# Top-2 expert choice on VectorE: MAX8 and MATCH_REPLACE replaced by pairwise comparisons and a rank

## The chip, the cores and the metric

The kernel runs on one core of a Trainium2 chip. The metric is the device time of one execution in microseconds; three executions are shown, and one of them was profiled.

## What is computed

The input x has 16 sequences of 1024 rows of 256 elements (float32). The reference, cut to what matters:

```python
def attn(x):                       # B, L = 16, 1024; 16 heads of 16
    q, k, v = heads(x @ Wq.T + bq), heads(x @ Wk.T + bk), heads(x @ Wv.T + bv)
    qk = einsum('bhld,bhrd->bhlr', q, k) / 4 + einsum('bhld,lrd->bhlr', q, rel_emb[r - l + 511])
    return merge(softmax(qk) @ v) @ Wo.T + bo

def ffn(x):                        # E, R, K = 6, 16, 2
    base_out = x @ base_W.T + base_b
    shared_out = (x @ shared_A.T) @ shared_B.T
    gate = softmax(x @ router_W.T + router_b)              # 6 per row
    topk_w, topk_i = top_k(gate, K)
    sparse_w = sum(one_hot(topk_i, E) * topk_w[..., None], axis=-2)
    sparse_w = sparse_w / (sum(sparse_w) + 1e-6)
    routed_outs = einsum('bser,eor->bseo', einsum('bsi,eri->bser', x, routed_A), routed_B)
    return base_out + shared_out + einsum('bseo,bse->bso', routed_outs, sparse_w)

x = x + layernorm(attn(layernorm(x)))
x = x + layernorm(ffn(layernorm(x)))
```

The change concerns `sparse_w`: of the 6 gates of a row the two largest are kept and the others set to 0.

## The kernel before

The 16384 rows are 128 tiles of 128 rows; a tile is the queries of one block of attention. Each tile goes through NG = 16 steps: 4 pairs of key blocks (`jp`) by 4 groups of 32 queries (`k`). Step g computes the scores of 32 queries and 16 heads against 256 keys. All engines run the same list of 16 steps in their own order of instructions, tied by semaphores; the loop over tiles is unrolled six times. In one pass over tile t the kernel does the attention of tile t (`att`), the projections of a tile of the next sequence (`proj`), the end of attention of tile t-1 (`a`) and the feed-forward part of tile t-2 (`b`). 126 passes have both `att` and `b`.

TensorE, in step g: the first half of the scores (L678, L684); `transpose_max` (L692), which waits for `s_rmax`, the maxima of step g-1; the second half of the scores; then the large products (`wide`: PV at L711 for k = 1 and 2, `transpose_parts` at L718 for k = 3, projections at k = 0) and the small ones (`mixed`); last `shift` (L701), which subtracts the maximum and waits for `s_nm`. Where `mixed` and `wide` come in which order is decided here; in steps 6 and 7 the large product comes behind the wait for `s_nmr`:

```python
wide_first = k == 1 or g in (0, 8)
if wide_first:
    wide(t, n, g, att, proj, a)
if old:
    pe.wait_ge(s_nmr, t * NG + g)
read = mixed(t, g, att, a, b)
if not wide_first:
    wide(t, n, g, att, proj, a)
```

VectorE, in step g: `spread(g-1)`, that is the reduction `nm` (L991, waits for `transpose_max`, raises `s_nmr`), a drain, and the product `nmm` (L994, raises `s_nm`); `maxima(g)`, that is `r` (L982, waits for the scores of step g, raises `s_rmax`); and `side(g)`, small work that belongs to other parts. Work of `side(g)` therefore stands between the maxima of step g and the `nm` of step g's result. `side(5)`, `side(6)` and `side(7)` hold the softmax of the router and the choice of the two experts.

GpSimd has a list of its own for each tile: among others the products of the partial results (`wp`, `osum`, L596 to L606), then for the projections `qkb` (L610) and `split` (L563 and L565), which writes a float32 tile as two float16 tiles, `qkh` and `qkl`, 128x512 elements; then, released by ScalarE's copies, `oT` and others; and the masks `rm` (L550), three instructions for each group of queries. `dve.drain()` and `pool.drain()` hold an engine's next instruction back until the ones before it have finished.

Of the kernel before, what the change touches and what calls it, by code (L numbers as in the profile page):

```python
# [12 lines left out]
E, R = 6, 16  # L13
P = 128
# [30 lines left out]
def sandwich_kernel(nc, x, wqT, bq, wkT, bk, wvT, bv, woT, bo, relT, baseT, base_b,  # L45
                    shAT, shBT, roAT, roBT, rtT, rtb, out):
    f32, f16 = mybir.dt.float32, mybir.dt.float16
    ALU = mybir.AluOpType
    ACT = mybir.ActivationFunctionType
    AX = mybir.AxisListType  # L50
# [8 lines left out]
    with ctx:  # L59
        def sb(name, shape, dt=f32):  # L60
            return ctx.enter_context(nc.sbuf_tensor(name, shape, dt))
# [7 lines left out]
        pick = sb("pick", [P, H // 2, P], f16)  # L69
        mask_h = sb("mask_h", [H, 2, IW], f16)  # L70
        mask_r = sb("mask_r", [P, RN], f16)
        mhalf = sb("mhalf", [P, 1])
        eps = sb("eps", [P, 1])
        one = sb("one", [P, 1])
# [87 lines left out]
        eg = sb("eg", [P, E])  # L162
        gsum = sb("gsum", [P, 1])
        rg = sb("rg", [P, 1])
        gate = sb("gate", [P, 8])
        order = sb("order", [P, 8])
        best = sb("best", [P, 8])
        rest = sb("rest", [P, 8])
        sw = sb("sw", [P, E])
        ssum = sb("ssum", [P, 1])  # L170
        ssume = sb("ssume", [P, 1])
# [334 lines left out]
        def _(pool):  # L506
            g = nc.gpsimd
# [3 lines left out]
            g.memset(mask_h[:, :, :], 1.0)  # L511
            g.memset(qm[:, :, :, :], 0.0)
            g.memset(mask_r[:, :], 1.0)
            g.memset(gate[:, :], -1.0)
            g.memset(best[:, :], -2.0)
            g.memset(mhalf[:, :], -0.5)
            g.memset(eps[:, :], EPS)
            g.memset(one[:, :], 1.0)
# [6 lines left out]
            def keep(v, op, base, pattern, mult):  # L525
                g.affine_select(out=v, in_=v, compare_op=op, fill=0.0, base=base, pattern=pattern,
                                channel_multiplier=mult)
# [11 lines left out]
            for (q, n), c in zip(RUNS, RCOL):  # L539
                lo = q * half - c // 3 * P  # L540
                keep(mask_r[:, c:c + n], ALU.is_ge, -lo, [[-half, n]], 1)
                pool.drain()
                keep(mask_r[:, c:c + n], ALU.is_ge, lo + half - 1, [[half, n]], -1)
            pool.drain().then_inc(s_cpool, 1)

            def mask(i):
# [393 lines left out]
        def _(dve):  # L940
            v = nc.vector
            def stats(st, mv, src):
                v.bn_stats(st[:, :], src)
                dve.drain()  # L944
                return v.bn_aggr(mv[:, :], st[:, :])  # L945

            def normal(dst, src, mv, rs):
                return v.tensor_scalar(dst, src, mv[:, 0:1], rs[:, 0:1], ALU.subtract, ALU.mult)  # L948
# [48 lines left out]
            def side(g, t, n, proj, a, b):  # L997

                if g == 1 and a:

                    dve.wait_ge(s_nmt, t * NJP)
                    v.tensor_reduce(nmin[:, :], nmt[:, :, :].rearrange("p j h -> p h j"), axis=AX.X,
                                    op=ALU.min)
                    dve.drain()
                    v.tensor_tensor(dm[:, :, :], nmin[:, :].rearrange("p (a h) -> p a h", a=1)
                                    .to_broadcast((P, NJP, H)), nmt[:, :, :], ALU.subtract).then_inc(s_dm, 1)
                if g == 2 and proj:

                    dve.wait_ge(s_x, (n + 1) * 16)
                    stats(st0, mv0, xin[:, :]).then_inc(s_mv0, 1)  # L1010
                if g == 3 and proj:
                    dve.wait_ge(s_rs0, n + 2)
                    dve.wait_ge(s_xTp, n + 1)
                    normal(xn[:, :], xin[:, :], mv0, rs0).then_inc(s_xn, 1)
                if g == 4 and b:
                    dve.wait_ge(s_hf, t - 1)
                    v.tensor_tensor(lg[:, :], hf[:, NA:NH], b_rt[:, :], ALU.add)
                    dve.drain()
                    v.tensor_reduce(nlm[:, :], lg[:, :], axis=AX.X, op=ALU.max, negate=True).then_inc(s_lg, 1)
                if g == 5 and b:  # L1020

                    dve.wait_ge(s_eg, t - 1)
                    v.reciprocal(rg[:, :], gsum[:, :])
                    dve.drain()
                    v.tensor_scalar(gate[:, 0:E], eg[:, :], rg[:, 0:1], None, ALU.mult)
                    dve.drain()
                    v.max(order[:, :], gate[:, :])
                if g == 6 and b:
                    dve.drain()
                    v.tensor_copy(best[:, 0:2], order[:, 0:2])  # L1030
                    dve.drain()
                    v.match_replace(rest[:, :], best[:, :], gate[:, :], 0.0)
                if g == 7 and a:
                    dve.wait_ge(s_osum, t)
                    v.reciprocal(rden[:, :], osum[:, :, 16])
                    dve.drain()
                    v.tensor_tensor(o[:, :, :], osum[:, :, 0:HD], rden[:, :].rearrange("p (h a) -> p h a", a=1)
                                    .to_broadcast((P, H, HD)), ALU.mult).then_inc(s_o, 1)
                if g == 7 and b:

                    dve.drain()
                    v.tensor_tensor(sw[:, :], gate[:, 0:E], rest[:, 0:E], ALU.subtract)
                    v.tensor_copy(hw[:, 0:R], hf[:, 0:R])
                if g == 8 and b:

                    dve.drain()
                    v.tensor_reduce(ssum[:, :], sw[:, :], axis=AX.X, op=ALU.add)
                    dve.drain()
                    v.tensor_scalar(ssume[:, :], ssum[:, :], 1e-6, None, ALU.add)
                if g == 9 and b:  # L1050
                    dve.drain()
                    v.reciprocal(rss[:, :], ssume[:, :])
                    dve.drain()
                    v.tensor_scalar(swn[:, :], sw[:, :], rss[:, 0:1], None, ALU.mult)
                    dve.drain()
                    v.tensor_tensor(hw[:, R:NA].rearrange("p (e r) -> p e r", r=R),
                                    hf[:, R:NA].rearrange("p (e r) -> p e r", r=R),
                                    swn[:, :].rearrange("p (e a) -> p e a", a=1).to_broadcast((P, E, R)),
                                    ALU.mult).then_inc(s_hw, 1)
                if g == 12 and a:  # L1060
                    dve.wait_ge(s_y, t)
                    stats(st1, mv1, y[:, :]).then_inc(s_mv1, 1)
                if g == 13 and b:
                    dve.wait_ge(s_y2, t - 1)
                    stats(st3, mv3, y2[:, :]).then_inc(s_mv3, 1)
                if g == 13 and a:
                    dve.wait_ge(s_rs1, t)
                    normal(yn[:, :], y[:, :], mv1, rs1).then_inc(s_yn, 1)
                if g == 14 and a:
                    dve.wait_ge(s_x1, t)  # L1070
                    stats(st2, mv2, x1[:, :]).then_inc(s_mv2, 1)
                if g == 14 and b:
                    dve.wait_ge(s_rs3, t - 1)
                    normal(y2n[:, :], y2[:, :], mv3, rs3).then_inc(s_y2n, 1)
                if g == 15 and a:
                    dve.wait_ge(s_rs2, t)
                    normal(xn1[:, :], x1[:, :], mv2, rs2).then_inc(s_xn1, 1)

            def tile(t, n, att, proj, a, b, ph=None):
                for g in range(NG):  # L1080

                    if a if g == 0 else att:
                        spread((g - 1) % NG, t * NG + g)
                    if att:
                        maxima(buffer(ph, g), t * NG + g + 1)
                    side(g, t, n, proj, a, b)
# [35 lines left out]
```

## Time and profile before

| | |
|---|---|
| time, median of 3 runs | 6092.84 us (6083.94 to 6094.3) |
| the profiled execution | 6094.3 us, span 6089.5 us |
| TensorE busy | 5848.4 us, 96% |
| VectorE busy | 4896.7 us, 80% |
| GpSimd busy | 3361.1 us, 55% |
| ScalarE busy | 3139.4 us, 52% |
| granted TensorE clock, mean | 0.986 |

The span goes from the first to the last instruction of the profiled execution. A busy share is a mean over the whole span and says nothing of the order in which engines wait for each other; for that one reads the chain of work that ended last and the timeline. The ends of matmuls in the timeline are modelled: a group's printed duration reaches beyond the start of the group behind it.

### The profile page before, as it was taken

What the parts mean: (1) busy time and instruction counts of PE and PEld (TensorE: products, weight loads), DVE (VectorE), ACT (ScalarE), POOL (GpSimd) and SP (SyncE); (2) the same over time, 40 slices, a digit from 0 to 9 for tenths busy, and PEclk for the clock granted to TensorE, in tenths of its full rate; (3) what the DMA queues carried; (4) which work ended last, traced back from release to release, by engine and by line L of the source; (5) the groups of instructions that cost most, each with busy time, mean ns of one, the idle gap of its engine ahead of it and who ended that gap; (6) DMA issues with size and microseconds to landing.
All of it is one profiled execution on the core that took longest, in us unless ns stands there. A gap on an engine that the chain in (4) does not pass through costs nothing.

```text
span 6089.5 us, 379534 instructions
## 1 busy us (share of the span) xinstructions
PE 5848.4 (96%) x161792; PEld 5428.5 (89%) x161792; DVE 4896.7 (80%) x10161; ACT 3139.4 (52%) x5145; POOL 3361.1 (55%) x5226
## 2 busy tenths in 40 slices
PE   3999999999999999999999999999999999999997
PEld 2999999999899999999999999999999999999896
DVE  2788888888788888888888888888888888888886
ACT  1555555555555555555555555555555555555554
POOL 4455555555555555555555555555555555555555
PEclk6999999999999999999999999999999999999998
DMA  4434343343433334343343433434343343433432
GB/s 109 96 84 111 93 108 88 92 111 86 110 94 96 96 92 112 84 106 100 81 116 93 106 90 95 105 90 112 89 102 94 93 105 89 107 95 86 113 92 52
DMA packets 1461395, 589.60 MB, mean 97 GB/s; under 512 B 1127504, under 2 KB 1425472, under 8 KB 1459696
## 3 DMA queue, kind: packets, MB, share of 16 engines
q1 hardware_dynamic: 1459696, 565.02, 37.5%
q8 instruction: 1302, 21.33, 1.5%
q14 instruction: 397, 3.25, 0.2%
HBM read 476.43 MB, written 89.78 MB: 93 GB/s over the span
## 4 chain that ended last, share of the span: by engine, by line
PE 83%; DVE 9%; issue 5%; DVEq 2%; POOLq 1%; POOL 0%; SPq 0%; ACT 0%; DMA 0%
PE sc L684 21%; PE pw L711 15%; PE sc L701 15%; PE sc L678 14%; PE pm L732 5%; PE pw L732 4%; PE pm L692 4%; PE pw L718 3%; DVE r L982 3%; DVE xn L948 2%; DVE y2n L948 1%; DVEq L993 1%; DVE nmm L994 1%; PE pm L745 1%; DVEq L944 1%
## 5 line engine op out<-in xcount | busy, mean ns | idle before, releaser
L982 DVE TRANSPOSE_TENSOR_REDUCE r<-sc 128x32 f16<-128x1024 f32 x2048 | 2543.3, 1242 | 91.0 <-PE sc L684 71.5
L867 ACT ACTIVATE prob<-sc 128x1024 f32<-128x1024 f32 x2048 | 2098.3, 1025 | 215.6 <-PE sc L701 163.8
L684 PE MATMUL sc<-rm,tw 128*128 128x48 f16 (+1 forms) x49152 | 2152.4, 195 | 34.9 <-issue 34.1
L684 PEld LDWEIGHTS sc<-rm,tw 128*128 128x128 f16 x49152 | 1758.2, 100 | 39.6 <-issue 39.1
L678 PE MATMUL sc<-qm,ks 96*128 96x64 f16 x32768 | 1639.7, 193 | 43.8 <-DMA ks<-qk_s 27.3
L678 PEld LDWEIGHTS sc<-qm,ks 96*128 96x128 f16 x32768 | 1302.2, 98 | 50.2 <-issue 47.5
L701 PE MATMUL sc<-nmm,pick 128*128 128x64 f16 x32768 | 1300.6, 193 | 29.1 <-DVE nmm L994 22.2
L701 PEld LDWEIGHTS sc<-nmm,pick 128*128 128x128 f16 x32768 | 1147.2, 98 | 166.8 <-issue 108.5
L991 DVE TENSOR_REDUCE nm<-pm 16x32 f16<-16x256 f32 x2048 | 837.7, 409 | 563.1 <-PE pm L692 553.2
L711 PE MATMUL pw<-prob,vs 128*32 128x128 f32 x32768 | 1111.2, 276 | 11.0 <-issue 2.1
L711 PEld LDWEIGHTS pw<-prob,vs 128*32 128x32 f32 x32768 | 838.8, 110 | 83.7 <-issue 10.4
L550 POOL TENSOR_TENSOR rm<-raw,mask_r 128x192 f16<-128x192 f16 (+1 forms) x1545 | 887.5, 604 | 33.5 <-DMA raw<-qk_s 21.9
L994 DVE TENSOR_TENSOR nmm<-nm,mask_h 16x64 f16<-16x64 f16 x2048 | 620.9, 303 | 188.9
L859 ACT ACTIVATE ot<-pw 128x512 f32<-128x512 f32 x512 | 305.9, 597 | 585.2 <-PE pw L711 585.2
L692 PE MATMUL pm<-ident,r 128*128 128x128 f16 x4096 | 569.3, 221 | 0.6 <-DVE r L982 0.6
L563 POOL TENSOR_TENSOR oT<-oT,one 128x256 f16<-128x256 f32 x128 | 78.5, 613 | 785.0 <-ACT oT L859 785.0
L859 ACT ACTIVATE nmt<-pm 128x16 f32<-128x16 f32 x512 | 94.3, 184 | 750.1 <-PE pm L745 750.1
L596 POOL TENSOR_TENSOR wp<-parts,wst 128x1088 f32<-128x1088 f32 x128 | 273.8, 2139 | 172.6 <-ACT parts L859 172.6
L557 POOL TENSOR_TENSOR ve<-mv,eps 128x1 f32<-128x1 f32 x521 | 114.9, 221 | 417.6 <-DVE mv L945 417.4
L859 ACT ACTIVATE parts<-pw 128x272 f32<-128x272 f32 x512 | 203.5, 398 | 263.6 <-PE pw L718 256.9
L718 PE MATMUL pw<-ident,ot 128*128 128x128 f32 x2048 | 323.0, 280 | 6.7
L559 POOL TENSOR_TENSOR rs<-ve,mhalf 128x1 f32<-128x1 f32 x521 | 286.7, 550 | 76.7 <-issue 2.8
(128 smaller groups left out, 5636.7 us busy)
## 6 DMA issues: line engine op xcount, KB each, us to landing
raw<-qk_s SPq DMA_DIRECT2D x3096, 64.0 KB, 3.0
tw<-tw_s SPq DMA_DIRECT2D x512, 288.0 KB, 3.7
v_s<-vpad SPq DMA_DIRECT2D x136, 256.0 KB, 3.3
vs<-v_s SPq DMA_DIRECT2D x64, 512.0 KB, 4.3
qm<-qk_s SPq DMA_DIRECT2D x774, 32.0 KB, 2.1
ks<-qk_s SPq DMA_DIRECT2D x384, 64.0 KB, 3.3
xin<-x SPq DMA_DIRECT2D x138, 128.0 KB, 3.6
qk_s<-qkh SPq DMA_DIRECT2D x272, 64.0 KB, 2.9
```

The lines of the kernel that those rows point to most:

```text
L550: last = g.tensor_tensor(rm[:, i, :, c * H:(c + n) * H].rearrange("p m (h e) -> p m h e", e=n), src[:, :, :, q:q + n], mask_r[:, c:c + n]. ...
L678: last = mm(bank[:, 2 * h * IW:(2 * h + 2) * IW], ks[:, h, j:j + P], qm[:, qb, 2 * h:2 * h + 2, i * IW:(i + 1) * IW], start=(h == 0), stop ...
L684: last = mm(out3[:, :, OCT * m + q:OCT * m + q + n], tw[:, s, jp, u:u + P], rm[:, i, m, r * H:(r + n) * H].rearrange("p (h e) -> p h e", e=n),
L692: last = mm(p_max[:, c * P:(c + 1) * P], r1[:, c * H:c * H + P], ident16[:, :], start=True, stop=True)
L701: last = mm(pairs[:, :, h, :], pick[:, h, :], nmm[:, :, :], start=False, stop=True, skip_group_check=True)
L711: last = mm(pw[32 * q:32 * q + 32, col * P:(col + 1) * P], vs[:, 2 * jp + c, h, :], prob[:, jp % 2, c, h, :], start=(c == 0), stop=(c == 1))
L732: last = mm(dst, lhs, rhs, start=(m == 0), stop=(m == len(steps) - 1))
L859: return A(dst, src, ACT.Copy)
L867: A(prob[:, jp % 2, :, :, i * IW:(i + 1) * IW], sc[:, 2 * buf:2 * buf + 2, :].rearrange("p c (h i) -> p c h i", i=IW), ACT.Exp).then_inc(s ...
L982: v.tensor_reduce(r1[:, 0:2 * H], sc[:, 2 * buf:2 * buf + 2, :].rearrange("p c (h i) -> p (c h) i", i=IW), axis=AX.X, op=ALU.max, apply_tr ...
L991: v.tensor_reduce(part, p_max[0:H, :].rearrange("h (q i) -> h i q", i=IW), axis=AX.X, op=ALU.max, negate=True).then_inc(s_nmr, 1)
L994: v.tensor_tensor(nmm[0:H, :, :], part.rearrange("h (a i) -> h a i", a=1) .to_broadcast((H, 2, IW)), mask_h[:, :, :], ALU.mult).then_inc(s ...
```

## The change

In place of taking the sorted gates with MAX8, copying the first two, and replacing these two in the gates by 0 with MATCH_VALUE_LOAD and MATCH_REPLACE (so that gates minus rest is left), the new code counts for each expert how many gates are larger, or equal and of a lower index (`tri`, a constant), and keeps the gates whose rank is below 2.

```diff
+        tri = sb("tri", [P, E, E])
...
-        gate = sb("gate", [P, 8])
-        order = sb("order", [P, 8])
-        best = sb("best", [P, 8])
-        rest = sb("rest", [P, 8])
+        gate = sb("gate", [P, E])
+        cgt = sb("cgt", [P, E, E])
+        ceq = sb("ceq", [P, E, E])
+        ceqt = sb("ceqt", [P, E, E])
+        cadd = sb("cadd", [P, E, E])
+        rank = sb("rank", [P, E])
...
-            g.memset(gate[:, :], -1.0)
-            g.memset(best[:, :], -2.0)
+            g.memset(tri[:, :, :], 1.0)
...
+            keep(tri[:, :, :], ALU.is_gt, 0, [[1, E], [-1, E]], 0)
             pool.drain().then_inc(s_cpool, 1)
...
                     v.reciprocal(rg[:, :], gsum[:, :])
                     dve.drain()
-                    v.tensor_scalar(gate[:, 0:E], eg[:, :], rg[:, 0:1], None, ALU.mult)
-                    dve.drain()
-                    v.max(order[:, :], gate[:, :])
+                    v.tensor_scalar(gate[:, :], eg[:, :], rg[:, 0:1], None, ALU.mult)
+
+                    ge = gate[:, :].rearrange("p (e a) -> p e a", a=1).to_broadcast((P, E, E))
+                    gf = gate[:, :].rearrange("p (a f) -> p a f", a=1).to_broadcast((P, E, E))
+                    dve.drain()
+                    v.tensor_tensor(ceq[:, :, :], gf, ge, ALU.is_equal)
+                    v.tensor_tensor(cgt[:, :, :], gf, ge, ALU.is_gt)
                 if g == 6 and b:
                     dve.drain()
-                    v.tensor_copy(best[:, 0:2], order[:, 0:2])
-                    dve.drain()
-                    v.match_replace(rest[:, :], best[:, :], gate[:, :], 0.0)
+                    v.tensor_tensor(ceqt[:, :, :], ceq[:, :, :], tri[:, :, :], ALU.mult)
+                    dve.drain()
+                    v.tensor_tensor(cadd[:, :, :], cgt[:, :, :], ceqt[:, :, :], ALU.add)
+                    dve.drain()
+                    v.tensor_reduce(rank[:, :], cadd[:, :, :], axis=AX.X, op=ALU.add)
...
                 if g == 7 and b:
 
                     dve.drain()
-                    v.tensor_tensor(sw[:, :], gate[:, 0:E], rest[:, 0:E], ALU.subtract)
+                    v.scalar_tensor_tensor(out=sw[:, :], in0=rank[:, :], scalar=2.0, in1=gate[:, :],
+                                           op0=ALU.is_lt, op1=ALU.mult)
                     v.tensor_copy(hw[:, 0:R], hf[:, 0:R])
```

## Rows read from the trace of the kernel before

**Rows 1.** The page: busy time of the engines, and the chain that ended last.
```profile
PE 5848.4 (96%) x161792; PEld 5428.5 (89%) x161792; DVE 4896.7 (80%) x10161; ACT 3139.4 (52%) x5145; POOL 3361.1 (55%) x5226
...
PE 83%; DVE 9%; issue 5%; DVEq 2%; POOLq 1%; POOL 0%; SPq 0%; ACT 0%; DMA 0%
```

**Rows 2.** The timeline of VectorE, one tile: start us, duration us, instruction.
```profile
3057.19 0.43 DVE L1025 TENSOR_SCALAR gate<-eg,rg 128x6 f32<-128x6 f32 x1
3057.69 0.17 DVE L1027 MAX8 order<-gate 128x8 f32<-128x8 f32 x1
3057.78 0.39 DVE L991 TENSOR_REDUCE nm<-pm 16x32 f16<-16x256 f32 x1
3058.26 0.67 DVE L994 TENSOR_TENSOR nmm<-nm,mask_h 16x64 f16<-16x64 f16 x1
3058.86 1.23 DVE L982 TRANSPOSE_TENSOR_REDUCE r<-sc 128x32 f16<-128x1024 f32 x1
3060.18 0.17 DVE L1030 COPY best<-order 128x2 f32<-128x2 f32 x1
...
3060.62 0.41 DVE L991 TENSOR_REDUCE nm<-pm 16x32 f16<-16x256 f32 x1
3061.12 0.18 DVE L994 TENSOR_TENSOR nmm<-nm,mask_h 16x64 f16<-16x64 f16 x1
...
3086.44 0.56 DVE L994 TENSOR_TENSOR nmm<-nm,mask_h 16x64 f16<-16x64 f16 x1
```

**Rows 3.** The timeline of GpSimd, same tile.
```profile
3056.55 1.04 POOL L563 TENSOR_TENSOR qkh<-qkb,one 128x512 f16<-128x512 f32 x1 [0.20 <-issue]
3057.73 1.16 POOL L565 TENSOR_TENSOR qkl<-qkb,qkh 128x512 f16<-128x512 f32 x1
3064.94 0.61 POOL L563 TENSOR_TENSOR oT<-oT,one 128x256 f16<-128x256 f32 x1 [6.04 <-ACT oT L859]
```

**Rows 4.** The timeline of TensorE, same tile, steps 6 and 7.
```profile
3057.68 0.52 PE L684 MATMUL sc<-rm,tw 128*128 128x48 f16 x12
3058.22 1.08 PE L711 MATMUL pw<-prob,vs 128*32 128x128 f32 x32
...
3060.31 0.28 PE L692 MATMUL pm<-ident,r 128*128 128x128 f16 x2
...
3060.65 0.52 PE L684 MATMUL sc<-rm,tw 128*128 128x48 f16 x12
3061.09 0.66 PE L718 MATMUL pw<-ident,ot 128*128 128x128 f32 x4
```

**Rows 5.** The timeline of all engines, at the program's start.
```profile
14.59 0.40 DVE L953 TENSOR_SCALAR w_k<-w_k 128x512 f32<-128x512 f32 x1
14.76 0.27 POOL L557 TENSOR_TENSOR ve<-mv,eps 128x1 f32<-128x1 f32 x1 [3.05 <-DVE mv L945]
14.90 0.16 DVE L954 TENSOR_SCALAR b_qk<-b_qk 128x2 f32<-128x2 f32 x1
```

**Rows 6.** Groups by line of VectorE: count, busy us, mean ns, idle before.
```profile
L948 DVE TENSOR_SCALAR xn<-x,mv,rs 128x256 f32<-128x256 f32 x128 | 111.7, 873 | 3.4 <-POOL rs L559 3.4
L948 DVE TENSOR_SCALAR y2n<-y,mv,rs 128x256 f32<-128x256 f32 x128 | 97.4, 761 | 1.0 <-POOL rs L559 1.0
L1037 DVE TENSOR_TENSOR o<-osum,rden 128x256 f32<-128x256 f32 x128 | 54.4, 425 | 9.6
L948 DVE TENSOR_SCALAR yn<-y,mv,rs 128x256 f32<-128x256 f32 x128 | 48.8, 381 | 0.2 <-POOL rs L559 0.2
L1042 DVE TENSOR_TENSOR sw<-gate,rest 128x6 f32<-128x6 f32 x128 | 21.3, 166 | 11.7
L1047 DVE TENSOR_REDUCE ssum<-sw 128x1 f32<-128x6 f32 x128 | 20.3, 159 | 12.6
```

**Rows 7.** The timeline of all engines, step 5 of the last tile with attention.
```profile
6010.03 0.17 DVE L1027 MAX8 order<-gate 128x8 f32<-128x8 f32 x1
...
6010.07 1.16 POOL L565 TENSOR_TENSOR qkl<-qkb,qkh 128x512 f16<-128x512 f32 x1
```

**Rows 8.** The timeline of all engines, another tile's step 1.
```profile
5490.45 0.22 DVE L1005 TENSOR_TENSOR dm<-nmin,nmt 128x64 f32<-128x64 f32 x1
...
5490.47 0.74 POOL L565 TENSOR_TENSOR xT<-xT 128x256 f16<-128x256 f32 x1
```

**Rows 9.** Line 565 of GpSimd: shortest, median and longest instruction in ns.
```profile
L565 POOL TENSOR_TENSOR xT<-xT x136: 667/671/738, 27.0 to 5999.3; 128x256 f16<-128x256 f32 x136
```

**Rows 10.** Line 557 of GpSimd, the same columns.
```profile
L557 POOL TENSOR_TENSOR ve<-mv,eps x521: 187/195/273, 14.8 to 6085.2; 128x1 f32<-128x1 f32 x174
```

**Rows 11.** Busy time in a stretch: engines, granted TensorE clock, DMA share.
```profile
3057.00:3066.00 9.00, 8.97 (x257) 8.54 (x253) 8.07 (x22) 5.64 (x8) 2.67 (x4) 1.00 0.52 124
```

## The prediction

> **What bounds the kernel now.** I read the page first: TensorE is busy for 5848 of 6089.5 us, and it has 83% of the chain that ended last, while VectorE is busy for 4897 us and has 9% of that chain [rows 1]. So the reader should look for the few places where TensorE stands still because VectorE is late. Those are not in the sums, they are in the timeline of one tile. There are 128 tiles of some 46 us with 16 steps each. The edit lies in VectorE's side work of steps 5, 6 and 7, so I read steps 5 to 8 of one tile on VectorE, GpSimd and TensorE [rows 2 to 4]. Below, 57.73 stands for 3057.73 us.
>
> What is to be seen there: in step 6 TensorE's second half of the scores starts at 57.68. Its 12 matmuls are issued over 0.36 us (in the next step from 60.65 to about 61.01), so they are issued by 58.04. The PV matmuls follow only at 58.22. In between TensorE waits for `s_nmr`, which the reduction nm at 57.78 raises at its end, 57.78 + 0.39 = 58.17 [rows 2, 4]. So this reduction is already on the path: TensorE loses 0.18 us to it. In step 7 the same wait is met with almost nothing to spare: nm ends at 60.62 + 0.41 = 61.03, the scores are issued by 61.01, and the transposes begin at 61.09 [rows 2, 4]. The nm of step 5's result stands right behind the instructions that the change replaces in side(5) (MAX8 starts at 57.69, nm at 57.78), so whatever makes side(5) longer makes TensorE wait, one for one.
>
> **The change, part by part.**
>
> *Setup.* Two memsets and one selection on GpSimd for `tri`, in place of two memsets. Afterwards GpSimd sits idle for 3.05 us, until VectorE's first statistics [rows 5]. Cost 0; without that cover a few tenths of a microsecond, once.
>
> *Step 7.* A tensor_tensor of 6 elements (166 ns, [rows 6]) becomes a scalar_tensor_tensor of 6 elements. No row shows that form. Below: the same 166 ns. Above: I allow 0.1 us a tile. I take 0, as it reads and writes the same number of elements.
>
> *Step 6.* COPY, MATCH_VALUE_LOAD and MATCH_REPLACE become two tensor_tensor of 36 elements and a reduction of 36 elements. A tensor_tensor takes 166 ns for 6 elements and 425 ns for 256, so 1.04 ns an element, which gives 197 ns for 36; a reduction of 6 takes 159 ns, so 190 ns for 36 [rows 6]. A drained instruction starts some 0.07 us after the end of the one ahead (gate ends at 57.62, MAX8 starts at 57.69); one that isn't drained starts 0.08 us before that end [rows 2]. In the old kernel COPY starts at 60.18 and nm at 60.62, 0.44 later. In the new one: 0.27 + 0.27 + 0.11 = 0.65. So +0.21 us on VectorE, if VectorE is what nm waits for.
>
> *Step 5.* MAX8 (0.17 us, one input) becomes two tensor_tensor of 36 elements, is_equal and is_gt, with no drain between them. By length that is +0.11 us: the second starts 0.11 after the first, and nm behind it. But GpSimd is busy here. Its subtraction `qkl` runs from 57.73 to 58.89, and VectorE's own tensor_tensor nmm, 0.18 us long elsewhere, starts at 58.26 and ends at 58.93, 0.04 after `qkl` [rows 2, 3]. So a VectorE tensor_tensor stands still while this GpSimd instruction runs; MAX8 and the reductions do not. The change puts two such instructions exactly here. The first would start where MAX8 does, at 57.69, 0.04 ahead of `qkl`. In the last tile with attention the two stand at 6010.03 and 6010.07, the same distance [rows 7]. It isn't luck: `gate` before it is itself held up until `qkh` ends (57.59), and both engines go on from there.
>
> Who goes first? (1) is_equal starts ahead of `qkl` by 0.04. A tensor_tensor `dm` that started 0.02 ahead of a GpSimd subtraction ran undisturbed in 0.22 us, and the subtraction took 0.74 [rows 8], against a median of 671 ns for this line and form [rows 9]. So is_equal wins. The subtraction was held for 0.07, till 90.54 (of 5490), though `dm` ended at 90.67: GpSimd is let in some 0.13 us ahead of the end. is_equal ends at 57.89, so `qkl` gets in at about 57.75. (2) is_gt would start at 57.80, when `qkl` has been waiting since 57.73. At the program's start there is the same figure: a tensor_scalar runs from 14.59 to 14.99, GpSimd's small add starts at 14.76 and waits, and another tensor_scalar follows without a drain at 14.90. The add ended at 15.03, 0.27 us long, where it takes 190 ns at the least [rows 10]; so it was held for 0.08, till about 14.84, ahead of the second one's start: it got in between the two [rows 5]. So I take it that `qkl` gets in between too.
>
> Then is_gt ends some 0.06 after `qkl`: 57.75 + 1.16 = 58.91, so 58.97. nm starts at 58.89 in place of 57.78 and ends at 59.28 in place of 58.17. The PV matmuls of step 6 start 1.1 us later. Nothing hides it: shift, scores and transposes behind them all shift by 1.1. The added 0.21 us of step 6 is then hidden, since VectorE has gained on TensorE: its nmm ends at 59.56 (was 58.93, +0.63), the maxima of step 6 at about 60.72, its three new instructions let go of VectorE by 61.46 (60.72 + 0.09 + 0.65), and the maximum that nm needs arrives only at 60.31 + 0.28 + 1.1 = 61.69 [rows 2, 4]. With that cover gone (in the rival below) it costs its full 0.21.
>
> What is late next: nothing that I can find. Everything from step 7 on hangs on TensorE and moves along. GpSimd's next work after `qkl` comes 6 us later [rows 3].
>
> The sum: 126 tiles have both attention and this side work; 126 x 1.10 = 139 us. The profiled execution took 6094.3 us (span 6089.5), the median is 6092.84, 1.5 lower. 6094.3 + 139 = 6233, less 1.5: **6232 us**.
>
> A rule that bears on this: the Trainium skill, "SBUF — State Buffer", section "Who interferes with whom", says that VectorE with two SBUF inputs and a GpSimd instruction that reads SBUF exclude each other, for the whole instruction, and that the order of issue decides. The trace agrees on the exclusion, with 0.67 against 0.18 us for nmm [rows 2]. For "the whole instruction" it doesn't: `dm` took 0.22 us and held the subtraction up by 0.07 only. By the rule `qkl` would wait till is_equal's end at 57.89, another 0.14 us, and the sum would be 126 x 1.24 = 156 us.
>
> **Rivals.**
>
> *The pair goes first* (chance 0.22). VectorE keeps its turn over both instructions. For it: their gap (57.75 to 57.80) is short, and no row shows a long GpSimd instruction that waits there. Against it: the add at 14.76. Then nm ends +0.14 late, `qkl` +0.13, nmm and the maxima of step 6 +0.13; now step 6's 0.21 counts: nm starts at 60.18 + 0.13 + 0.65 = 60.96 in place of 60.62, and TensorE waits for it. About 0.34 a tile, 43 us: 6136.
>
> *No exclusion for these instructions*, as both inputs are the same tile (0.05). nm of step 5 is 0.11 late, nm of step 6 0.21: 126 x 0.21 = 26 us: 6119.
>
> *The first also loses, or GpSimd is held for longer* (0.12). Both comparisons wait for `qkl`, +0.1, or `qkl` waits till is_equal ends, +0.14: 126 x 1.2 = 151, 126 x 1.24 = 156: 6244 to 6249.
>
> *Not slower* (0.05). In steps 14 and 15 VectorE is held up by GpSimd's masks as well: y2n takes 761 and xn 873 ns, where yn, the same work, takes 381 [rows 6], and nmm 0.56 in place of 0.18 [rows 2]. That is 0.38 + 0.49 + 0.38 = 1.25 us a tile. If the longer tile moved the two engines against each other so that these collisions fell away, it would be returned; from 1.10 on the change costs nothing, and with all of it the sum is 126 x (1.10 - 1.25) = -19 us: 6074. Against it: GpSimd's work there is released by steps of TensorE and VectorE that move along.
>
> The forecast, `qkl` between the pair, has 0.50. The remaining 0.06 is for what I haven't seen, a clock that falls in the new gaps above all; in the stretch with this tile's edit it is 1.00 [rows 11].
>
> **How the numbers follow.** The measurement tells about 0.2%, 12 us. All of the first four cases are slower by more: 0.50 + 0.22 + 0.05 + 0.12, and most of the rest, so slower 0.93; same 0.03; faster 0.04. The likeliest has its own range: 1.0 to 1.25 us a tile, and the 0 to 0.1 of step 7, 6219 to 6260. To leave out no more than 2 in 10, the range must reach down to the pair that goes first: 6125 to 6262.
>
> **What would show it.** In the changed profile: is_gt about 1.17 us long, ending just behind `qkl`, and is_equal 0.2; `qkl` at 1.16 to 1.2 us; TensorE 1.1 to 1.3 us idle ahead of the PV matmuls of step 6, put down to nm; no longer idle ahead of step 7's transposes. If is_gt takes 0.2 and `qkl` 1.3, the pair went first. I'm wrong altogether if the comparisons start before `qkh` ends, if the clock falls, or if steps 14 and 15 change.

## The result

The changed kernel takes 6230.68 us (median of 4 runs, 6229.27 to 6231.38), the kernel before 6088.39 us (4 runs, 6079.57 to 6094.3). The ratio is 1.0238, with a 95% interval of 1.0225 to 1.0250: 142 us slower. The forecast was 6232, +139, counted from the 6092.84 that the kernel before had shown by then. The profiled execution has a span of 6233.7 us. Every execution behind the ratios here had a mean granted clock of 0.985 to 0.994; one, of the kernel with both edits below, had 0.879 and took 6274 us, and its ratio leaves it out.

First the page of the changed kernel: the busy time of the engines, and the chain that ended last (against [rows 1]).

```profile
PE 5857.5 (94%) x161792; PEld 5428.1 (87%) x161792; DVE 4998.5 (80%) x10289; ACT 3139.6 (50%) x5145; POOL 3362.3 (54%) x5226
...
PE 73%; DVE 13%; issue 6%; DVEq 6%; POOLq 1%; ACT 1%; POOL 0%; SPq 0%; DMA 0%
```

TensorE does the same work in a longer span: its share of the chain falls from 83 to 73%. VectorE is busy for only 102 us more, less than the 142 that the kernel lost. Where these 102 us lie is seen in the groups by line of VectorE (count, busy us, mean ns, idle before):

```profile
L1034 DVE TENSOR_TENSOR cgt<-gate 128x36 f32<-128x36 f32 x128 | 142.7, 1115 | 0.0
...
L1039 DVE TENSOR_TENSOR cadd<-cgt,ceqt 128x36 f32<-128x36 f32 x128 | 25.6, 200 | 9.5
L1033 DVE TENSOR_TENSOR ceq<-gate 128x36 f32<-128x36 f32 x128 | 25.2, 197 | 9.6
L1037 DVE TENSOR_TENSOR ceqt<-ceq,tri 128x36 f32<-128x36 f32 x128 | 25.1, 196 | 11.7
L1041 DVE TENSOR_REDUCE rank<-cadd 128x6 f32<-128x36 f32 x128 | 24.5, 191 | 10.3
...
L1051 DVE SCALAR_TENSOR_TENSOR sw<-rank,gate 128x6 f32<-128x6 f32 x128 | 21.3, 166 | 11.8
```

The five new groups take 243 us; the four instructions that they replace in steps 5 and 6 took 75. The rest of the difference is time that older instructions no longer spend behind GpSimd, `nmm` above all: its 2048 instructions took 620.9 us in the kernel before, and here

```profile
L997 DVE TENSOR_TENSOR nmm<-nm,mask_h 16x64 f16<-16x64 f16 x2048 | 583.9, 285 | 204.7 <-issue 19.4
```

Four tensor_tensor of the same shape: three take 0.2 us, and `cgt` (is_gt) takes 1.115 us in the mean. The timeline of one tile shows why; here VectorE, from `gate` in step 5 to the nm of step 6's result (start us, duration us; against [rows 2]):

```profile
3079.69 0.30 DVE L1028 TENSOR_SCALAR gate<-eg,rg 128x6 f32<-128x6 f32 x1
3080.07 0.20 DVE L1033 TENSOR_TENSOR ceq<-gate 128x36 f32<-128x36 f32 x1
3080.18 1.15 DVE L1034 TENSOR_TENSOR cgt<-gate 128x36 f32<-128x36 f32 x1
3081.26 0.41 DVE L994 TENSOR_REDUCE nm<-pm 16x32 f16<-16x256 f32 x1
3081.75 0.18 DVE L997 TENSOR_TENSOR nmm<-nm,mask_h 16x64 f16<-16x64 f16 x1
3081.87 1.25 DVE L985 TRANSPOSE_TENSOR_REDUCE r<-sc 128x32 f16<-128x1024 f32 x1
3083.21 0.20 DVE L1037 TENSOR_TENSOR ceqt<-ceq,tri 128x36 f32<-128x36 f32 x1
3083.48 0.20 DVE L1039 TENSOR_TENSOR cadd<-cgt,ceqt 128x36 f32<-128x36 f32 x1
3083.76 0.19 DVE L1041 TENSOR_REDUCE rank<-cadd 128x6 f32<-128x36 f32 x1
3084.11 0.41 DVE L994 TENSOR_REDUCE nm<-pm 16x32 f16<-16x256 f32 x1 [0.16 <-PE pm L695]
```

GpSimd, the same tile (against [rows 3]):

```profile
3080.11 1.17 POOL L568 TENSOR_TENSOR qkl<-qkb,qkh 128x512 f16<-128x512 f32 x1
```

And TensorE, steps 6 and 7 of that tile (against [rows 4]):

```profile
3080.18 0.52 PE L687 MATMUL sc<-rm,tw 128*128 128x48 f16 x12
3081.71 1.08 PE L714 MATMUL pw<-prob,vs 128*32 128x128 f32 x32 [1.02 <-DVE nm L994]
```

Here too, 80.11 stands for 3080.11. The reader is to see one chain. `qkl` runs from 80.11 to 81.28. is_gt was due at 80.18 and ends at 81.33, 0.05 after it. nm follows, ends at 81.67, and TensorE's PV matmuls begin at 81.71. That is 1.53 after the scores at 80.18; in the kernel before the two stood 0.54 apart [rows 4]. Behind that VectorE even waits for TensorE ahead of the next nm (0.16 us, the last row of VectorE), although step 6's side work has become longer.

That this holds for the whole kernel is in the list of waits of the changed kernel (us in total, times, longest); the kernel before has no such entry for the PV matmuls:

```profile
PEld pw L714 <- DVE nm L994: 148.0, 126, 1.3
PE pw L714 <- DVE nm L994: 132.8, 126, 1.1
```

126 times, once in each tile with attention and this side work: some 1.08 us in 122 of them and 0.31 in the other 4, to which the part on the prediction comes back.

### The profile page after: what moved, and what is told of

The parts are those of the page before. It is cut to its first block, busy times and chain, and to the rows that moved or that the text cites. A ratio compares the mean times of both kernels' runs of the same rounds, so it can differ in the third digit from the quotient of the medians.

```text
span 6233.7 us, 379790 instructions
## 1 busy us (share of the span) xinstructions
PE 5857.5 (94%) x161792; PEld 5428.1 (87%) x161792; DVE 4998.5 (80%) x10289; ACT 3139.6 (50%) x5145; POOL 3362.3 (54%) x5226
## 4 chain that ended last, share of the span: by engine, by line
PE 73%; DVE 13%; issue 6%; DVEq 6%; POOLq 1%; ACT 1%; POOL 0%; SPq 0%; DMA 0%
PE sc L687 18%; PE pw L714 14%; PE sc L704 13%; PE sc L681 12%; DVE r L985 5%; PE pm L735 5%; DVEq L996 4%; PE pw L735 4%; PE pm L695 3%; PE pw L721 3%; DVE xn L951 2%; DVE nm L994 1%; DVE nmm L997 1%; DVE y2n L951 1%; PE pm L748 1%
## 5 line engine op out<-in xcount | busy, mean ns | idle before, releaser
L997 DVE TENSOR_TENSOR nmm<-nm,mask_h 16x64 f16<-16x64 f16 x2048 | 583.9, 285 | 204.7 <-issue 19.4
```

Source lines behind the costliest of these rows:

```text
L997: v.tensor_tensor(nmm[0:H, :, :], part.rearrange("h (a i) -> h a i", a=1) .to_broadcast((H, 2, IW)), mask_h[:, :, :], ALU.mult).then_inc(s ...
```

## The experiments

The differences below are worked out from the ratio to the kernel before, in us of a time of some 6090. By its ratio the change itself costs 145 us (137 to 152), by the medians 142.

**The comparison moved to step 6.** The changed kernel, with one of its instructions in another place (`ge` and `gf` are set again there, left out here):

```diff
                     v.tensor_tensor(ceq[:, :, :], gf, ge, ALU.is_equal)
-                    v.tensor_tensor(cgt[:, :, :], gf, ge, ALU.is_gt)
                 if g == 6 and b:
                     dve.drain()
+                    v.tensor_tensor(cgt[:, :, :], gf, ge, ALU.is_gt)
                     v.tensor_tensor(ceqt[:, :, :], ceq[:, :, :], tri[:, :, :], ALU.mult)
```

> The changed kernel with is_gt moved from step 5 to the start of step 6's side work, ahead of the multiplication by tri; the same instructions, the same results. Exclusion theory (is_gt costs 1.1 us a tile because it stands behind GpSimd's qkl, not by its length): in step 6 no GpSimd instruction runs, so is_gt takes 0.2 us; step 5 is as before within 0.05 us; step 6's side work is 0.11 + 0.21 = 0.32 us longer than before and no longer hidden: about +0.34 us a tile, 43 us over before, some 6131. Rival, length and count of the new instructions: no difference to the changed kernel, +142 us, 6230.

Measured: 6134.74 us, ratio 1.0075 (1.0047 to 1.0103), some +45 us. In its timeline of VectorE, is_gt now starts in step 6, beside no GpSimd instruction, and takes 0.20 us:

```profile
3081.01 0.20 DVE L1038 TENSOR_TENSOR cgt<-gate 128x36 f32<-128x36 f32 x1
3081.12 0.19 DVE L1039 TENSOR_TENSOR ceqt<-ceq,tri 128x36 f32<-128x36 f32 x1
3081.39 0.20 DVE L1041 TENSOR_TENSOR cadd<-cgt,ceqt 128x36 f32<-128x36 f32 x1
3081.66 0.19 DVE L1043 TENSOR_REDUCE rank<-cadd 128x6 f32<-128x36 f32 x1
3081.77 0.40 DVE L994 TENSOR_REDUCE nm<-pm 16x32 f16<-16x256 f32 x1
```

nm follows `rank` at once: step 6's work is now on the path, as the expectation had it. The same instructions in the same number cost 45 us here and 142 there; length and count are ruled out as the cause of the other 100 or so.

**The kernel before, with one spare tensor_tensor.** Its result is read by nothing.

```diff
                     v.max(order[:, :], gate[:, :])
+                    ...                                       # ge and gf, as in the change
+                    v.tensor_tensor(spare[:, :, :], gf, ge, ALU.is_gt)
```

> The kernel before with one spare tensor_tensor of 36 elements (is_gt of the gates with themselves, into a tile that nothing reads) right behind MAX8 in step 5. Exclusion theory: it starts 0.08 us after MAX8 and so 0.04 after qkl, waits for its end, takes about 1.15 us, and costs 1.07 to 1.1 us a tile, 135 to 139 us: all that the change cost, with everything else of it left out. Rival, length: one instruction of 0.2 us, its 0.11 on the path: 14 us; then most of the 142 must come from step 6's new work.

Measured: 6218.71 us, ratio 1.0214 (1.0185 to 1.0243), some +130 us, 5 to 9 below what was expected and in its interval. Two tiles of its timelines, VectorE:

```profile
2879.70 0.18 DVE L1031 TENSOR_TENSOR spare<-gate 128x36 f32<-128x36 f32 x1
...
3018.33 1.16 DVE L1031 TENSOR_TENSOR spare<-gate 128x36 f32<-128x36 f32 x1
```

and GpSimd, the same two tiles:

```profile
2878.35 1.16 POOL L566 TENSOR_TENSOR qkl<-qkb,qkh 128x512 f16<-128x512 f32 x1
...
3018.29 1.16 POOL L566 TENSOR_TENSOR qkl<-qkb,qkh 128x512 f16<-128x512 f32 x1
```

At 3018 `qkl` starts 0.04 ahead and the spare instruction takes 1.16. At 2879 `qkl` had ended at 2879.51, and the same instruction takes 0.18. `qkl` is over by then in 15 of the 128 tiles, and 2 tiles have no `qkl` here at all; in the other 111 the spare instruction takes 1.16 or 1.17. 111 x 1.07 = 119 us is most of what was measured. So one added instruction of 0.18 us, with all the rest of the change left out, costs nine tenths of the change.

**The control: a spare reduction in the same place.**

```diff
                     v.max(order[:, :], gate[:, :])
+                    ...                                       # gf, as in the change
+                    v.tensor_reduce(spare[:, :], gf, axis=AX.X, op=ALU.add)
```

> The control to the kernel before with a spare tensor_tensor: in the same place a tensor_reduce over the same 36 elements (one SBUF input, 0.19 us by length). Exclusion theory: it runs through in 0.19 us beside qkl and costs only its length on the path, 0.11 us a tile, 14 us. Rival (anything placed there behind MAX8 costs a microsecond, for example because VectorE's queue or the drain is late): 130 us and more.

Measured: 6103.54 us, ratio 1.0017 (1.0002 to 1.0031), some +10 us. The group by line of VectorE in this kernel, and one tile on VectorE and GpSimd:

```profile
L1031 DVE TENSOR_REDUCE spare<-gate 128x6 f32<-128x36 f32 x128 | 22.0, 172 | 0.0
```

```profile
3070.49 0.17 DVE L1031 TENSOR_REDUCE spare<-gate 128x6 f32<-128x36 f32 x1
```

```profile
3070.45 1.16 POOL L566 TENSOR_TENSOR qkl<-qkb,qkh 128x512 f16<-128x512 f32 x1
```

It takes 0.17 us in each of the 128 tiles, and in 109 of them `qkl` is running beside it. So the place isn't what costs a microsecond, the form of the instruction is. The two forms differ in several things: the tensor_tensor reads two inputs from SBUF and the reduction one, and the reduction writes 6 elements in place of 36. No run separates these.

**The changed kernel, with GpSimd's subtraction held back.** VectorE's instructions are the changed kernel's. `split` is written out, with one wait between its two instructions: for `nmm` of step 5's result.

```diff
-                    split([flat(qkh[:, :, :]), flat(qkl[:, :, :])], flat(qkb[:, :, :]), s_qks)
+                    g.tensor_tensor(flat(qkh[:, :, :]), flat(qkb[:, :, :]), ones_like(flat(qkb[:, :, :])), ALU.mult)
+                    pool.drain()
+                    if att:
+                        pool.wait_ge(s_nm, t * NG + 6)
+                    g.tensor_tensor(flat(qkl[:, :, :]), flat(qkb[:, :, :]), flat(qkh[:, :, :]),
+                                    ALU.subtract).then_inc(s_qks, 1)
```

> The changed kernel, VectorE untouched; GpSimd's qkl alone waits until VectorE's nmm of step 5 is done. Exclusion theory: is_gt takes 0.2 and nmm 0.18 us in step 5; nm comes 0.11 us later than before, step 6's longer work is hidden by nmm's gain of 0.49: 0.11 to 0.14 a tile, 14 to 18 us over before, some 6105; the change loses nine tenths of its cost. Rival, length and count on VectorE: stays at +142. Second rival: qkl's later end makes something else late (the store of the projections, the next tile's loads), then it lies in between.

Measured: 6107.06 us, ratio 1.0031 (1.0017 to 1.0044), some +19 us. VectorE's timeline in this kernel:

```profile
3059.93 0.20 DVE L1038 TENSOR_TENSOR ceq<-gate 128x36 f32<-128x36 f32 x1
3060.04 0.19 DVE L1039 TENSOR_TENSOR cgt<-gate 128x36 f32<-128x36 f32 x1
3060.15 0.41 DVE L999 TENSOR_REDUCE nm<-pm 16x32 f16<-16x256 f32 x1
3060.64 0.18 DVE L1002 TENSOR_TENSOR nmm<-nm,mask_h 16x64 f16<-16x64 f16 x1
...
3063.01 0.41 DVE L999 TENSOR_REDUCE nm<-pm 16x32 f16<-16x256 f32 x1 [0.17 <-PE pm L700]
```

and GpSimd's:

```profile
3060.90 1.16 POOL L621 TENSOR_TENSOR qkl<-qkb,qkh 128x512 f16<-128x512 f32 x1 [1.08 <-DVE nmm L1002]
```

GpSimd now waits for VectorE (1.08 us), and VectorE no longer for GpSimd. is_gt is back to 0.19, and 87% of the loss is gone with no instruction of VectorE changed. With the two experiments before it, the cause is shown from both sides: the collision brought into the old kernel costs it, taken out of the new one it returns it.

**Towards a faster kernel: no division ahead of the choice.** The kernel before; MAX8 works on the exponentials, and so do MATCH_REPLACE and the subtraction behind it (left out here).

```diff
-                    v.reciprocal(rg[:, :], gsum[:, :])
-                    dve.drain()
-                    v.tensor_scalar(gate[:, 0:E], eg[:, :], rg[:, 0:1], None, ALU.mult)
-                    dve.drain()
-                    v.max(order[:, :], gate[:, :])
+                    v.tensor_scalar(gs6[:, :], gsum[:, :], 1e-6, None, ALU.mult)
+                    v.max(order[:, :], eg[:, :])
...
-                    v.tensor_scalar(ssume[:, :], ssum[:, :], 1e-6, None, ALU.add)
+                    v.tensor_scalar(ssume[:, :], ssum[:, :], gs6[:, 0:1], None, ALU.add)
```

> The kernel before with the router's division left out ahead of the choice: MAX8 and MATCH_REPLACE work on the exponentials, and 1e-6 times their sum is added to the sum of the two chosen, so the quotients are the same in exact arithmetic. In side(5) a reciprocal, a drain, gate (0.37 to 0.43 us, held up by qkh) and a drain give way to one small tensor_scalar. nm of step 5 was 0.08 to 0.12 us behind the maxima it needs; that wait goes, the pass from there has nothing else on the path: 0.1 us a tile, 10 to 15 us faster than before (0.2%), at the edge of what can be told. Rival: nm stays just as late since TensorE's own order sets it: no difference.

Measured: 6070.87 us, ratio 0.9965 (0.9953 to 0.9977), 21 us faster; more than expected, and not where it was expected. The distance from one step's maxima to the next, averaged over 124 tiles, is 0.04 us shorter in steps 5 and 6 together. The rest lies elsewhere: step 14 is 0.19 shorter, step 15 0.09 and step 9 0.07, while step 13 is 0.15 longer and step 12 0.10. All 16 steps come to 0.15 us a tile, 19 us. The group of y2n, which stands in step 14 (against [rows 6], 761 ns):

```profile
L949 DVE TENSOR_SCALAR y2n<-y,mv,rs 128x256 f32<-128x256 f32 x128 | 64.6, 505 | 1.0 <-POOL rs L560 1.0
```

In 86 of 128 tiles y2n is no longer held up and takes 0.38 to 0.40 us; in the kernel before it took 0.76 or more in 126. What step 14 gains by it, steps 12 and 13 lose again. Why these two engines stand differently in step 14 after an edit in step 5 isn't settled. What I can point to: ahead of some instructions VectorE waits for nothing that the profile shows, in the kernel before 18.8 us in total and all of it ahead of the maxima, here 13.0 us ahead of the maxima, 9.6 ahead of nmm and 9.6 ahead of the statistics' aggregate. They stood in steps 9 to 11 of the old kernel, in 21 tiles each, and stand in steps 12 and 13 here, the two that became longer. That they move the collision is argued, not shown.

**Towards a faster kernel: the masks held back.** The kernel before, GpSimd's list:

```diff
                 if att:
+                    if a:
+                        pool.wait_ge(s_xn1, t)
                     for i in range(1, NI - 1):
                         pool.wait_ge(s_scores, t * NG + NG - NI + i + 1)
                         mask(i)
```

> The kernel before with GpSimd's masks of groups 1 and 2 held until VectorE's normalisation xn of step 15 is done. Exclusion theory: xn takes 0.38 in place of 0.87 us, and the path through VectorE in steps 14 and 15 becomes shorter by up to 0.49 us a tile, 60 us; but the masks start 1.4 us later and nmm of step 15 still stands behind one, and TensorE waits only part of xn's time: I expect 0.2 to 0.3 us a tile, 25 to 40 us faster. Rival: the masks are then late for steps 1 and 2 of the next tile, or GpSimd's later work is late at step 3: no difference or slower by up to 100 us.

Measured: 6085.46 us, ratio 0.9990 (0.9980 to 1.0000): at most 0.2%, 25 to 40 us were expected. VectorE's group and GpSimd's timeline in this kernel:

```profile
L950 DVE TENSOR_SCALAR xn<-x,mv,rs 128x256 f32<-128x256 f32 x128 | 48.1, 376 | 1.3 <-POOL rs L559 1.3
```

```profile
3048.62 3.41 POOL L550 TENSOR_TENSOR rm<-raw,mask_r 128x192 f16<-128x192 f16 x6 [1.49 <-DVE xn L950]
```

xn takes 376 in place of 873 ns, as it should, and the distance between the maxima of step 15 and the next is 0.21 us shorter in the median. But the masks wait 1.49 us for xn, and the next tile's steps 1 and 2 are longer by 0.06 and 0.16 us. The first half of the theory held, and the gain was lost again about where the rival put it, in the steps that use these masks. That the masks are what is late there is argued; which of the waits ends last wasn't taken apart.

**Both of these**, and **no division with `qkl` held back** (the edits as above).

> Both of these on the kernel before: without the division, and the masks held back. If the gains lie in different steps (5 and 15) they add: 35 to 55 us faster than before. If only one of them is real, as that one alone.

> The kernel before without the division and with qkl held until nmm of step 5 is done. nmm takes 0.18 in place of 0.67 us, the maxima of step 6 come 0.49 us earlier, but in step 6 nm waited for TensorE already, so by the timeline nothing of it reaches the path: the same as without the division alone, within 5 us. Rival: each removed wait on VectorE counts: 0.49 us a tile, 60 us faster.

Measured, in this order: 6069.76 us, ratio 0.9964 (0.9951 to 0.9976), and 6068.05 us, ratio 0.9960 (0.9946 to 0.9975). Neither can be told from the kernel without the division alone (0.9965). For the first that is a miss: 35 to 55 us were expected, some 22 came. For the second it is what was expected, and its rival, 60 us, is out. The last one is the counterpart to the fourth experiment: the same wait on GpSimd gave back some 125 us where the collision was on the path, and nothing that can be told where only nmm of step 5 stands behind `qkl`. What VectorE's waiting for GpSimd costs here depends on where it stands, not on its sum.

## Why the prediction was right

By its own steps:

- *The path in step 6.* That TensorE waits for the nm of step 5's result ahead of the PV matmuls was read from a gap of 0.18 us in the old kernel. It held: the list of waits names this pair 126 times, though with 1.00 to 1.14 us idle, 1.08 in the mean, where 1.1 to 1.3 were forecast.
- *is_equal goes first.* It starts 0.04 us ahead of `qkl` in 122 tiles and takes 197 ns, never more than 198. Right there. `qkl` takes 1.170 in the median (1.162 before), so it is held by 0.01 us; the prediction had 0.02, the end of is_equal less 0.13.
- *`qkl` gets in between the pair.* This was the choice that decided between +43 and +139, and it rested on one row at the program's start. Right: is_gt takes 1.15 or 1.16 us in 122 of the 126 tiles and ends 0.05 after `qkl` (predicted 0.06).
- *The cost on TensorE*, 1.10 us a tile. The distances from maxima to maxima grow by 0.62 us in step 5 and 0.44 in step 6, 1.06 together, averaged over 124 tiles; the sum over all 16 steps is 1.11. In the median tile steps 5 and 6 take 7.03 in place of 5.92 us, +1.11 where 1.10 was forecast. Some 126 x 1.06 = 133 us is the mechanism; the other 0.05 us a tile is a sum of differences of both signs in other steps (+0.12 in step 8, +0.13 in 13, -0.07 in 9, -0.05 in 3, and smaller ones), which the forecast didn't have. So some 6 of the 139 us agree by luck. These differences don't belong to the collision: the first and the fourth experiment, which have the same new instructions without it, show +0.12 to +0.14 in these two steps as well. They come from 21 tiles in step 8 and 24 in step 13, and in 21 of them each VectorE stands idle in that step for nothing that the profile shows; in the old kernel such waits, 18.8 us in total, stood in steps 9 to 11. Why they move isn't shown.
- *Step 6's longer work is hidden.* By length it was right to 4 ns: 196 and 200 ns for the products (197 said), 191 for the reduction (190). VectorE waits 0.16 us for TensorE behind it. With the cover gone, in the first experiment, it shows.
- *Step 7.* scalar_tensor_tensor takes the 166 ns of the tensor_tensor that it replaces; the allowance of 0.1 us wasn't needed.
- *The clock* stayed at a mean of 0.986.
- *Missed:* that the distance between is_equal and `qkl` is the same in all tiles ("it isn't luck"). It was shown by the sample and the last tile only. In 4 of the tiles with attention `gate` was held up until the end of `qkl`, not of `qkh`: `qkl` had started 1.26 us ahead of is_equal and was over, and is_gt took 0.19. There steps 5 and 6 take 6.26 us, 0.77 less than elsewhere, 3 us in all. The old kernel's trace had it too, in 9 of its 126 tiles; in this one `gate` ends 0.02 after `qkl`:

```profile
1997.56 0.56 DVE L1025 TENSOR_SCALAR gate<-eg,rg 128x6 f32<-128x6 f32 x1
```

```profile
1996.93 1.16 POOL L565 TENSOR_TENSOR qkl<-qkb,qkh 128x512 f16<-128x512 f32 x1
```

The rivals: the pair going first (6136) and no exclusion (6119) are ruled out by is_gt's duration. That GpSimd is held to is_equal's end, the rule of the Trainium skill ("SBUF — State Buffer", "Who interferes with whom") taken to the letter, would have made `qkl` 0.16 us longer; it is 0.01 longer. The same section's order of issue, and its remark that a reduction never collides, agree with the runs: 0.172 us for the reduction where the tensor_tensor took 1.16. Steps 14 and 15 returned next to nothing: -0.04 and +0.02 us a tile. But they did change, which the prediction took for a sign of being wrong altogether: y2n took 695 ns in the mean in place of 761, 0.38 to 0.41 in 26 tiles in place of 2; xn took 863 in place of 873. One slip of the sum: the likeliest case's upper end, 1.35 us a tile, comes to some 6263; the text gives 6260 for it once and 6262 once.

## What to carry to other kernels

Price a small VectorE instruction by what GpSimd runs at that moment: a tensor_tensor with two SBUF inputs took its 0.2 us or the rest of GpSimd's instruction, and the one that was due first went first, pair or not. A single tensor input is no guarantee: the reductions and MAX8 ran through, the tensor_scalar `gate` was held up. Then ask what is queued right behind it: here a reduction that TensorE waits for, which turned 0.2 into 1.1 us a tile, while a delay of 0.5 us of nmm alone cost nothing that can be told. The cheapest cure was on the other engine, one wait that holds GpSimd's instruction back where it has slack.

## What I had not expected of the hardware

GpSimd was let in between two VectorE instructions that follow each other without a drain at a distance of 0.11 us, in all 122 tiles in which it was waiting. And an edit away from them, the division left out in step 5, changed the collisions in step 14 of the same pass (y2n 761 to 505 ns), and the differences in other steps, of both signs, were larger than the one in its own place.
